# The second attention's row loop: unrolled in the program, or a hardware loop on every engine

### What is the reference?

```python
x = L0_attn_x                       # (4, 1024, 128)
xn = _layernorm(x)
x = x + _L0_attn_ref(xn, ...) + _L0_ffn_ref(xn, ...)
xn = _layernorm(x)
x = x + _L1_attn_ref(xn, ...) + _L1_ffn_ref(xn, ...)

def _L1_attn_ref(x, wq, bq, wk, bk, wv, bv, wo, bo, rel_bias):   # 16 heads of 8
    q, k, v = proj(wq, bq), proj(wk, bk), proj(wv, bv)
    scores = jnp.einsum('bhqd,bhkd->bhqk', q, k) / np.sqrt(HEAD_DIM)
    bias = jnp.transpose(rel_bias[bucket_ids], (2, 0, 1))
    attn = jax.nn.softmax(scores + bias[None], axis=-1)
    out = jnp.einsum('bhqk,bhkd->bhqd', attn, v)
    ...
    return jnp.einsum('blc,dc->bld', out, wo) + bo
```

### What was edited?

In `quads`, which every engine runs with its own `one`, the loop over the first three rows becomes a hardware loop with the row `r` in a register. Its body is four turns; it is run three times. The first turn and the last three turns stay outside it. Inside the loop the turn number `4r + k + 1` and the row are register values, and so are the counts of the waits that hold them, the row of the loads of queries and keys (`load_rows`), the row that GpSimd's `stage` copies, and the row that `add_out` adds to and SyncE stores.

```diff
--- before.py
+++ after.py
@@ -1073,7 +1073,7 @@
                 def quads(eng, one):
 
                     one(0, 0, 0, 0, place["first", -1], True, False)
-                    for r in range(B - 1):
+                    with eng.Fori(0, B - 1) as r:
                         for k in range(QUADS):
                             one(QUADS * r + k + 1, r + (k + 1) // QUADS, (k + 1) % QUADS, r, place["turn", k], False, False)
                     for k in range(QUADS - 1):
```

### Where does the old version spend its time?

One profiled execution on the slowest core, in us unless ns is written; L12 is line 12 of the kernel. 1 busy time (PEld: TensorE's weight loads), 2 busy tenths in 40 slices (PEclk: granted clock), 3 DMA queues, 4 the chain that ended last, 5 costly groups with the idle time before them and its releaser, 6 DMA issues. The chain is left out here.

```text
span 2379.3 us, 48357 instructions
## 1 busy us (share of the span) xinstructions
PE 2188.9 (92%) x19395; PEld 1358.6 (57%) x19395; DVE 1677.7 (71%) x2042; ACT 1380.6 (58%) x2174; POOL 157.3 (7%) x283
## 2 busy tenths in 40 slices
PE   3699999999999999999999976999999999999998
PEld 2466676666666666666666653544444444444444
DVE  8677667676777777676767773577777877777781
ACT  4456565555656565656555553256666666666666
POOL 2101010010101010100001002010000000000000
PEclk8799999999999999999999987999999999999999
DMA  4000000000000000000000047202111001211000
GB/s 106 10 1 0 0 0 0 0 0 0 0 0 0 0 0 0 0 0 0 0 0 0 0 47 211 44 2 30 26 19 28 19 20 31 32 22 19 11 2 10
DMA packets 41094, 41.15 MB, mean 17 GB/s; under 512 B 21345, under 2 KB 33601, under 8 KB 40866
## 3 DMA queue, kind: packets, MB, share of 16 engines
q1 hardware_dynamic: 39458, 38.00, 8.2%
q10 hardware_dynamic: 1536, 1.69, 0.3%
HBM read 27.71 MB, written 11.70 MB: 17 GB/s over the span
## 5 line engine op out<-in xcount | busy, mean ns | idle before, releaser
L1543 DVE TENSOR_REDUCE nm_half<-slot 128x2 f32<-128x1024 f32 x512 | 607.5, 1223 | 185.9 <-PE slot L1305 136.8
L1526 ACT ACTIVATE pT<-slot 128x1024 f32<-128x1024 f32 x512 | 505.8, 1026 | 266.3 <-PE slot L1409 210.9
L810 ACT ACTIVATE prob<-slot,negmax 128x1024 f32<-128x1024 f32 (+6 forms) x448 | 316.6, 717 | 229.9 <-DVE negmax L857 153.6
L662 PE MATMUL slot<-k_hl,q_hl 64*128 64x512 f32 (+3 forms) x2560 | 360.4, 374 | 64.6 <-ACT prob L810 62.0
L662 PEld LDWEIGHTS slot<-k_hl,q_hl 64*128 64x128 f32 x2560 | 264.9, 198 | 105.7 <-ACT prob L810 39.9
L679 PEld LDWEIGHTS slot<-ident,prob 128*128 128x128 f32 x2304 | 254.1, 141 | 87.9 <-issue 61.9
L679 PE MATMUL slot<-ident,prob 128*128 128x128 f32 x2304 | 288.3, 275 | 0.0
L549 DVE COPY probT<-slot 128x768 f32<-128x768 f32 (+1 forms) x192 | 166.8, 869 | 162.1 <-PE slot L679 159.4
L691 PE MATMUL yspace<-probT,v_sb 128*64 128x512 f32 (+3 forms) x1536 | 275.9, 494 | 0.0
L1375 PE MATMUL yspace<-pT,v 128*32 128x512 f32 x2048 | 266.9, 603 | 1.6 <-ACT y_raw L1513 0.8
L1403 PE MATMUL slot<-qs,ks 49*128 49x512 f32 x1024 | 240.8, 472 | 15.1 <-DVE nm_half L1543 7.5
(11 more groups left out here) (235 smaller groups left out, 2548.6 us busy)
## 6 DMA issues: line engine op xcount, KB each, us to landing
qs<-q_hi SPq DMA_DIRECT2D x60, 64.0 KB
qs<-q_lo SPq DMA_DIRECT2D x60, 64.0 KB
ks<-k_hi SPq DMA_DIRECT2D x60, 64.0 KB
ks<-k_lo SPq DMA_DIRECT2D x60, 64.0 KB
x_tok<-in_L_attn_x_dram SPq DMA_DIRECT2D x4, 512.0 KB, 7.3
q_hi<-qk_out SPq DMA_DIRECT2D x4, 512.0 KB, 4.7
q_lo<-qk_out SPq DMA_DIRECT2D x4, 512.0 KB, 5.0
k_hi<-qk_out SPq DMA_DIRECT2D x4, 512.0 KB, 5.0
```

What stands on the lines that cost most here:

```text
L662: last = nc.tensor.matmul(own_ps[a][:, o:o + m], q_hl[hq][own, i * P:(i + 1) * P], k_hl[hk][own, o:o + m], start=(k == 0), stop=(k == 3 an ...
L810: last = nc.scalar.activation(prob[a][:, p_at(i, 0, w)], ps[:, o:o + w], ACT.Exp, bias=negmax[:, i, a:a + 1], accum_out=sums[:, i, a:a + 1])
L1526: nc.scalar.activation(pT[hp][m % PT_DEEP][:, :, :], slot[at["x", n] % RING][:, :].rearrange("p (j t) -> p j t", t=BANK), ACT.Exp)\
L1543: nc.vector.tensor_reduce(nm_half[:, h, :, p * TPB + i], slot[pos % RING][:, :].rearrange("p (a t) -> p a t", t=BANK), AX.X, ALU.max, nega ...
```

### What were the times without the change?

| | before |
|---|---|
| median of 3 runs | 2377.25 us (2377.14 to 2381.07) |
| the profiled execution's own time | 2381.07 us |
| its span | 2379.3 us |
| TensorE matmul (PE) busy | 2188.9 us, 92% |
| TensorE weight load (PEld) busy | 1358.6 us, 57% |
| VectorE (DVE) busy | 1677.7 us, 71% |
| ScalarE (ACT) busy | 1380.6 us, 58% |
| GpSimd (POOL) busy | 157.3 us, 7% |
| mean granted TensorE clock | 0.969 of full |

### What was expected?

The prediction took TensorE to bound the second attention, busy 781.09 of 810.00 us. It summed 2377.3 us, 6 us for the jumps and 2 us for register work to 2385 us, range 2376 to 2404.

### What happened to the run time?

The edit cost 0.91% of the run time.

| | before | after |
|---|---|---|
| median (6 runs each) | 2376.55 us (2369.45 to 2381.07) | 2396.95 us (2391.76 to 2401.76) |
| ratio | | 1.0091, 95% interval 1.0073 to 1.011 |
| span of the profiled execution | 2379.3 us | 2395.1 us |

The change made the kernel about 20 us slower. The two profiled executions differ by 15.8 us only, as the one before the change is the slowest of its six.

A forecast was written before the change was run, and what follows sets the result against it.

The forecast's parts named there:

- TensorE's taken back edges: Second attention's new loop: two jumps from body end to start, each estimated to stop TensorE 2 to 4 us.
- a body too long to be kept: Second attention's loop: 0.29 MB of TensorE instructions, seven times the first layer's kept 42 KB, expected not to be kept.
- 6 for the jumps: Two back edges in the second attention: estimated at 4 to 8 us together, entered in the sum as 6 us.
- register work: Calculations for TensorE's waits, about a hundred a quad of 49 us, mostly done while queued matmuls run; allowed 2 us.
- the standstill of 2 to 4 us a jump: At each of two back edges in the second attention, estimated from a small transfer's landing in 1.9 us.
- ScalarE and VectorE might stand still one after another: At the second attention's back edges: the reason given for estimating 2 to 4 us of standstill at each.
- length decides: First layer's 42 KB body is kept without a gap; the second attention's 0.29 MB body was expected not to be.
- the prediction's 620: First layer's hardware loop: about 620 TensorE instructions a turn, or 42 KB, taken as kept.
- The way to the other side: Fetches ahead of the jump hide, TensorE's idle takes the rest: 2377 us; chances faster 0.06, within 0.2% 0.34.
- TensorE's 29 us of idle: Second attention: TensorE busy 781.09 of 810.00 us; the idle might take what the queue doesn't hide.

### Why was the prediction right, and where its sum was off?

**The cause was right.** The prediction had the loss come from TensorE's taken back edges, the jumps from the end of the loop's body to its start, into a body too long to be kept. With TensorE alone written out the kernel took 2380.01 us (ratio to before 1.0008, interval 0.9994 to 1.0022). With TensorE alone in the loop it took 2394.61 us (1.0072, 1.0052 to 1.0092), against 1.0091 for the whole change. TensorE's jumps are the main cause: the two turns that hold them grew by 8.70 and 7.67 us, 16.4 of the 17.9 us by which the second attention's turns grew.

**The range held, and the size was off by a factor of more than two.** The forecast was 8 us more, 6 for the jumps and 2 for register work; the measured medians differ by 20.4 us. The step that failed is the standstill of 2 to 4 us a jump, taken from a small transfer that landed in 1.9 us. A jump cost 7.7 to 8.7 us, of three parts, at the first of the two jumps:

- TensorE stood still for 5.21 us between the last matmul of a pass and the first of the next. Its branch instruction took 5.63 us: the first fetch of 16 KB started 1.6 us after it, a second one had landed 2.7 us later, and the next instruction started another 1.4 us later. With the row's 512 KB store moved away from the jump TensorE's matmuls still stood for 3.21 us, around one fetch of 1.40 us. So a landing time is no measure of a refill.
- It stood still again for 1.11 us eight matmuls later, for the next fetch: the matmuls went on 1.4 us after it was through.
- The standstill cost it its clock. The granted clock was 1.00 up to the jump, 0.69 on average in the gap, 0.52 in the 7.25 us after it, near the lower of the two levels (1.2 of 2.4 GHz), and 1.00 again from 1824.2 us. Of the 8.70 us by which that turn grew, 5.21 + 1.11 = 6.3 us were standstill and 2.4 us came with the slow matmuls, which the prediction didn't have.

**That ScalarE and VectorE might stand still one after another was wrong.** With these engines in the loop and TensorE written out, the turns with their back edges took 51.07 us, like their neighbours. Their bodies are short, 367 and 264 instructions, and their taken branches took 0.05 and 0.06 us. After a jump they only waited for TensorE, ScalarE for 8.4 us and VectorE for 9.4 us.

**The register work was sized about right, and put in the wrong place.** The prediction laid it to some hundred waits a turn on TensorE. With TensorE alone in the loop it does 109 register calculations in a pass of four turns, 27 a turn, and its turns without a jump are as before to 0.07 us. What the rest costs, 2.2 us over fifteen turns, appears with the other engines in the loop. That it comes through TensorE's waits for their answers is likely, and not shown wait by wait. That the sum of 2 us nearly fits is luck.

**That length decides was right; the bound was not known.** By the instructions that TensorE executes in one pass, a body of 4667 (the changed kernel), 2363 and 1851 (with matmuls left out) is fetched again in each pass. One of 1083 is not: no instruction fetch of TensorE from 1900 to 2400 us, and no gap at its first jump. The first layer's body, 649 instructions, is kept too; the prediction's 620 was near. The Trainium skill, "Advanced Engine Details and Errata", section ISA Cache, gives 128 KB for TensorE in lines of 16 KB or 256 instructions. By that 1851 instructions, 7.2 lines or an estimated 116 KB, would just fit, if the body touches no more than eight lines; the trace has nine fetches in each pass behind a back edge, so this loop wasn't kept. Whether it touches a ninth line no run shows. The Trainium skill, "Runtime: NRT & Kernel Launch", section Instruction fetch mechanics, says that a taken branch to a target outside the window of two pages of 16 KB has to fetch it before execution goes on. The trace agrees that execution waits, with 5.21 us of standstill, and disagrees on the window for TensorE: 1083 instructions are more than four such pages and were kept.

**The way to the other side didn't come.** That fetches would hide behind queued work, or in TensorE's 29 us of idle, would have needed a queue longer than the refill. The last 24 matmuls of a pass run for 2.9 us after they start, and the first of the next pass started 8.1 us after them. The idle is waits for slots of at most 0.5 us each, which a standstill of 5 us can't use.

**The store's part.** SyncE's store of a row is issued 0.7 to 0.8 us before each of the two jumps, and moving it away took 3.6 us from their price, to 6.1 and 6.5 us from 8.6 and 7.6, each against the turns without a jump of the same execution. The traces show where it acts. The first fetch started 0.9 to 1.0 us after TensorE's branch at the three jumps where no store was moving just then, and 1.6 to 2.5 us after it at three where the store kept the DMA engines 0.70 to 0.84 busy. One of the three quick ones had the store in its old place, but issued only 0.1 us before the branch, with TensorE alone in the loop. At the four jumps of the shorter bodies that weren't kept the DMA engines were 0.27 to 0.47 busy in that microsecond, and the fetch started after 1.4 to 2.0 us. Each of these is one execution.

What stays open: what fills the 1 us before a fetch without store traffic and the 1.4 us from its landing to the next instruction, and why the changed kernel's first jump fetched twice before it went on.

### What carries over to other kernels?

Before a written-out stretch becomes a loop, count the instructions that one pass executes on the engine that bounds the stretch. Count them in a trace, with weight loads and waits, as one matmul of the program can be two: here 1083 were kept and 1851 were not, and in the full kernel each taken back edge cost 6 to 9 us on TensorE. A large transfer that starts just before the jump makes it dearer. Price a standstill of TensorE by the gap and by the slow matmuls after it, and look for both in the waits put down to issue and in the granted clock around them. A gap can be hidden by queued matmuls: the length of the branch instruction shows the refill itself, here 3.3 to 5.6 us against 0.2 us where the body is kept. If a program must be short, the other engines can take the loop: with TensorE alone written out the time was that of the kernel before within its interval.

### What did the runs show of the hardware that was not expected?

Fewer matmuls made the kernel slower. With the band matmuls left out and only one of two score matmuls done, the second attention's turns rose from between 50 and 55 us to between 64 and 71 us, and the kernel's one run took 2630.0 us against 2380.25 us for the kernel before. The granted clock from 1560 to 2600 us was 0.57, where the kernel before has 1.00. TensorE's busy time grew although it did less than half of the matmuls:

```profile
1560.00:2600.00 1040.00, 981.43 (x3162) 331.37 (x3160) 589.26 (x567) 511.89 (x529) 6.45 (x15) 0.57 0.08 14
```

With the band matmuls alone left out the clock was 0.92 written out and 0.89 with the loop, and the kernel took 2358.73 and 2385.77 us. Such runs can tell whether a body is kept; what a part of the work costs can't be read from them without their clock.
